# GpSimd splits of late q and k, first transfers, second layer norm and dummy matmuls in an eight-core audio tower

## What was changed

- `place`, its cast and its semaphore move: the cast goes to the start of the second layer norm block.
- The first piece of x is loaded as four transfers of one sequence each (both shifts), ahead of the vectors `tokv`; TensorE waits for the weights alone, ScalarE for the vectors.
- q and k of all four sequences stay in `whole`. In the first block only sequences one and two are split; those of three and four are split by GpSimd in attention, in nine steps a sequence, two steps after the row maxima's split in each of the first nine half rounds. The multiplication by 0.25 becomes a step of its own.
- VectorE's LSTM preparation is left out of attention's first sequence and doubled in its third.
- Dummy matmuls: 3 + 2 + 3 are added around the last turns of attention, 4 + 2 removed at the start of the second layer norm, and 16 become 4 before the LSTM.
- The Gelu table is loaded ahead of attention's last two copies, the Tanh table at the end of the second layer norm; its `square(1)` comes ahead of the Sqrt table, `square(0)` ahead of `gelu(3)`.

```diff
-                sp.dma_start(tokw[:, :, :], tok_w).then_inc(s_tok, 16)
+                sp.dma_start(tokw[:, :, :], tok_w).then_inc(s_tokw, 16)
+                for i in range(2):
+                    sp.dma_start(X[0:D, i * T_IN:(i + 1) * T_IN], x[:, i * T_IN:(i + 1) * T_IN]).then_inc(s_x[0], 16)
+                    sp.dma_start(X[D:2 * D, i * T_IN:(i + 1) * T_IN], x[:, i * T_IN + 1:(i + 1) * T_IN + 1]).then_inc(s_x[0], 16)
                 sp.dma_start(tokv[:, :], tok_v).then_inc(s_tok, 16)
-                for i in range(PIECES):
+                for i in range(1, PIECES):
...
-                pe.wait_ge(s_tok, 32)
+                pe.wait_ge(s_tokw, 16)
...
-                        pe.wait_ge(s_x[n // (B_ALL // PIECES)], 32)
+                        pe.wait_ge(s_x[n // (B_ALL // PIECES)], 64 if n == 0 else 32)
...
+        whole = [[sb(f"whole_{'qk'[j]}{i}", [C, T], on=attn_scope) for i in range(B)] for j in range(2)]
+        EARLY = 2
...
                 for n in range(B):
                     gelu(n, 0)
+                    if 1 <= n <= EARLY:
+                        cast_rest(n - 1)
                     gelu(n, 1)
-
-                    act.wait_ge(s_ge[1], n + 1)
-                    nc.scalar.activation(parts[1][n][:, 0, :], qs[1][n % 2][:, :], ACT.Copy).then_inc(s_kc, 1)
+                    if n < EARLY:
+                        cast_k(n)
                     gelu(n, 2)
-
-                    act.wait_ge(s_kr, 2 * n + 1)
-                    nc.scalar.activation(parts[1][n][:, 1, :], rest[1][n % 2][:, :], ACT.Copy).then_inc(s_kc, 1)
...
-                for n in range(B):
-                    k, pa, r = qs[1][n % 2], parts[1][n], rest[1][n % 2]
+                for n in range(EARLY):
+                    k, pa, r = qs[1][n], parts[1][n], rest[1][n % 2]
...
                 for n in range(B + 1):
-                    if n < B:
+                    if n < EARLY:
                         split_q(n)
                     if n >= 1:
                         copy_v(n - 1)
...
-                for n in range(2, B):
-
+                for n in range(EARLY, B):
+
+                    sp.wait_ge(s_late, LATE_STEPS * (n - EARLY + 1))
                     sp.wait_ge(s_av, (n - 1) * HALVES * NCH)
...
+                    if step == 0:
+                        nc.gpsimd.tensor_tensor(q[:, :], q[:, :], quarter[:, 0:1].broadcast_to([C, T]), ALU.mult).then_inc(s_late, 1)
+                    if step == 1:
+                        nc.gpsimd.tensor_tensor(pq[:, 0, :], q[:, :], ones, ALU.mult).then_inc(s_late, 1)
+                    if step == 2:
+                        nc.gpsimd.tensor_tensor(r[:, :], q[:, :], pq[:, 0, :], ALU.subtract).then_inc(s_late, 1)
+                    if step == 3:
+                        nc.gpsimd.tensor_tensor(pq[:, 1, :], r[:, :], ones, ALU.mult).then_inc(s_late, 1)
+                    if step == 4:
+                        nc.gpsimd.tensor_tensor(pq[:, 2, :], r[:, :], pq[:, 1, :], ALU.subtract).then_inc(s_late, 1)
...
                     for h in range(HALVES):
                         split(n, h, h % 2)
+                        g = n * HALVES + h
+                        for i in range(2 * g, min(2 * g + 2, LATE_STEPS * (B - EARLY))):
+                            late_part(i)
...
                 for k in range(NCH):
                     times_v(B - 1, HALVES - 1, k, 1)
+                pe.wait_ge(s_max, 4 * B * HALVES)
+                keep_clock(s_bank[0], 3)
                 turn(2 * B - 1)
+                keep_clock(s_bank[0], 2)
                 turn_back(2 * B - 1)
+                keep_clock(s_bank[0], 3)
...
+                nc.scalar.preload_act_table(ACT.Gelu)
                 take_o(2 * B - 1)
                 store_o(2 * B - 1)
...
-                        set_up_lstm(dve, n, h)
+                        for part in ((), (0,), (1, 2), (3,))[n]:
+                            set_up_lstm(dve, part, h)
...
-                keep_clock(4)
                 wo(0)
                 wo(1)
-                keep_clock(2)
                 wo(2)
...
-                nc.scalar.preload_act_table(ACT.Gelu)
...
-                for n in range(B):
-                    gelu(n)
+                gelu(0)
+                gelu(1)
+                gelu(2)
                 square(0)
+                gelu(3)
+                square(1)
                 nc.scalar.preload_act_table(ACT.Sqrt)
-                square(1)
                 root(0)
...
                 for n in range(1, B):
                     copy_rstd(n)
+                nc.scalar.preload_act_table(ACT.Tanh)
...
             def _(dve):
+                nc.vector.tensor_copy(place[:, :], const(K_PLACE)[0:BROWS, :]).then_inc(s_pl, 1)
...
-            ENTRY_FILL = 16
+            ENTRY_FILL = 4
...
-                nc.scalar.preload_act_table(ACT.Tanh)
...
-                nc.vector.tensor_copy(place[:, :], const(K_PLACE)[0:BROWS, :]).then_inc(s_pl, 1)
```

More of the change, by code:

```diff
@@ L118, in audio_tower @@
         bp = sb("bp", [BROWS, GATES], bf16)
+        place = sb("place", [BROWS, C], bf16)
+        s_pl = sem("place_ready")
         w_sel = sb("w_sel", [C, 3, S])
@@ L178, in audio_tower @@
             cps = [ps(f"conv{i}", on=p) for i in range(4)]
-            s_tok, s_par, s_eps = sem("conv_weights_loaded"), sem("params_loaded"), sem("eps_set")
+            s_tokw, s_tok, s_par, s_eps = sem("conv_weights_loaded"), sem("conv_vectors_loaded"), sem("params_loaded"), sem("eps_set")
             s_x = [sem(f"x_loaded{i}") for i in range(PIECES)]
@@ L251, in _ @@
             def _(act):
-                act.wait_ge(s_tok, 32)
+                act.wait_ge(s_tok, 16)
                 def seq(n, par):
@@ L313, in audio_tower @@
             sd = sb("ln1_sd", [CH, B, 2, NCH], on=p)
-            qs = [[sb(f"qkv{j}{i}", [C, T], on=p) for i in range(2)] for j in range(3)]
+            qs = whole + [[sb(f"v{i}", [C, T], on=p) for i in range(2)] * 2]
             rest = [[sb(f"rest{j}{i}", [C, T], on=p) for i in range(2)] for j in range(2)]
@@ L373, in turn_v @@
                     for c in range(NCH):
-                        last = nc.tensor.transpose(vtp[0:CH, c * C:(c + 1) * C], qs[2][n % 2][:, c * CH:(c + 1) * CH], ident)
+                        last = nc.tensor.transpose(vtp[0:CH, c * C:(c + 1) * C], qs[2][n][:, c * CH:(c + 1) * CH], ident)
                     last.then_inc(s_vt, 1)
@@ L422, in gelu @@
                     act.wait_ge(s_pr[j], n + 1)
-                    if n >= 2:
-                        act.wait_ge((s_split, s_kr, s_vt)[j], (4 * (n - 1), 2 * (n - 1), n - 1)[j])
-                    nc.scalar.activation(qs[j][n % 2][:, :], pq[j][:, 0:T], ACT.Gelu, bias=ab[:, j:j + 1]).then_inc(s_ge[j], 1)
+                    if j == 2 and n >= 2:
+                        act.wait_ge(s_vt, n - 1)
+                    nc.scalar.activation(qs[j][n][:, :], pq[j][:, 0:T], ACT.Gelu, bias=ab[:, j:j + 1]).then_inc(s_ge[j], 1)
                 for n in range(B + 2):
@@ L435, in _, with cast_k, cast_rest @@
                         copy_rstd(n - 2)
+                def cast_k(n):
+                    act.wait_ge(s_ge[1], n + 1)
+                    nc.scalar.activation(parts[1][n][:, 0, :], qs[1][n][:, :], ACT.Copy).then_inc(s_kc, 1)
+                def cast_rest(n):
+                    act.wait_ge(s_kr, 2 * n + 1)
+                    nc.scalar.activation(parts[1][n][:, 1, :], rest[1][n % 2][:, :], ACT.Copy).then_inc(s_kc, 1)
                 for n in range(B):
                     gelu(n, 0)
+                    if 1 <= n <= EARLY:
+                        cast_rest(n - 1)
                     gelu(n, 1)
-                    act.wait_ge(s_ge[1], n + 1)
-                    nc.scalar.activation(parts[1][n][:, 0, :], qs[1][n % 2][:, :], ACT.Copy).then_inc(s_kc, 1)
+                    if n < EARLY:
+                        cast_k(n)
                     gelu(n, 2)
-                    act.wait_ge(s_kr, 2 * n + 1)
-                    nc.scalar.activation(parts[1][n][:, 1, :], rest[1][n % 2][:, :], ACT.Copy).then_inc(s_kc, 1)
             @block.gpsimd
@@ L476, in split_q @@
                 def split_q(n):
-                    q, pa, r = qs[0][n % 2], parts[0][n], rest[0][n % 2]
+                    q, pa, r = qs[0][n], parts[0][n], rest[0][n % 2]
                     dve.wait_ge(s_ge[0], n + 1)
@@ L510, in _ @@
             def _(sp):
-                for n in range(2):
+                for n in range(EARLY):
                     sp.wait_ge(s_split, 4 * n + 1)
@@ L535, in audio_tower @@
             ri = sb("ri", [CH, 2 * HEADS], on=p)
+            late_rest, quarter = sb("late_rest", [C, T], on=p), sb("quarter", [C, 1], on=p)
+            s_quarter, s_late, LATE_STEPS = sem("quarter_set"), sem("late_parts"), 9
             of = sb("of", [CH, 2, C], on=p)
@@ L576, in split, with late_part @@
                     nc.gpsimd.tensor_tensor(mp[m][:, 2, :], nr[:, :], mp[m][:, 1, :], ALU.subtract).then_inc(s_sp, 1)
+                def late_part(i):
```

(27 more changed lines are left out.)

## The computation

```python
# x: (32, 500, 64); T = 496 after the convolution over 5 taps
y = relu(einsum('btk,ok->bto', windows(x), W) + b)
y = (y - mean) * rsqrt(var + eps) * gamma + beta        # mean, var over batch and time
n = layernorm(y)
q, k, v = (gelu(n @ Wj.T + bj) for j in "qkv")          # 8 heads of 16
y = y + gelu(softmax(q @ k.T / 4) @ v @ Wo.T + bo)
x_t = layernorm(y)                                      # LSTM of 496 steps, 4 modules
# a step: logits = [h, c, x_t] @ W_sel.T + b_sel; s = argmax(logits)
# g = x_t @ W_ih[s].T + h @ W_hh[s].T + b; c, h from the four gates of g
return y + h_of_all_steps
```

## The kernel as it stood

| what | value |
|---|---|
| median of 3 runs (lowest to highest) | 1445.57 us (1445.06 to 1450.93) |
| profiled execution: time, span of its slowest core | 1440.36 us, 1438.5 us |
| spans of the eight cores | 1428.7 to 1438.5 us |
| PE, ACT, DVE, POOL busy | 1404.1, 702.7, 627.0, 67.0 us |
| first convolution matmul | at 7.61 us |
| first matmul of the layer norm block | at 87.50 us |
| first matmul of attention | at 123.77 us |
| first matmul of the second layer norm block | at 258.90 us |
| first LSTM matmul (first of its block) | at 279.45 us |

### Its profile

How to read it: one execution, slowest core, us unless ns; L and a number is a source line. 1 busy time by engine, 2 the same in 40 slices (tenths; PEclk the granted TensorE clock), 3 DMA queues, 4 the chain that set the end, 5 groups by cost and what they waited for, 6 DMA issues and landing times.

```text
span 1438.5 us, 84392 instructions; the slowest of 8 cores (1428.7 to 1438.5 us)
## 1 busy us (share of the span) xinstructions
PE 1404.1 (98%) x38076; PEld 1139.4 (79%) x38076; DVE 627.0 (44%) x2775; ACT 702.7 (49%) x3734; POOL 67.0 (5%) x172
## 2 busy tenths in 40 slices
PE   7988999899999999999999999999999999999999
PEld 3344666588888888888888888888888888888887
DVE  1237776244444444444444444444444444444443
ACT  2245777444444444444444444444444444444444
POOL 5003222000000000000000000000000000000000
PEclk9999999999999999999999999999999999999998
DMA  9307330000000000000000000000000000000000
GB/s 217 98 12 75 44 44 2 1 5 4 6 5 6 4 6 4 6 5 6 5 6 5 6 5 6 4 6 4 6 4 6 4 6 4 6 4 6 5 6 5
DMA packets 13540, 23.85 MB, mean 17 GB/s; under 512 B 2284, under 2 KB 10620, under 8 KB 12924
## 3 DMA queue, kind: packets, MB, share of 16 engines
q1 hardware_dynamic: 13180, 18.44, 7.3%
HBM read 11.32 MB, written 1.02 MB: 9 GB/s over the span
## 4 chain that ended last, share of the span: by engine, by line
issue 74%; PE 5%; POOL 1%; POOLq 0%; DVE 0%; ACT 0%; DVEq 0%
PE g_ig L1036 1%; PE g_lf L1056 1%; PE cr L1111 1%; POOL ob L987 1%; PE g_lf L1036 1%; PE g_o L1043 0%; PE g_lf L1050 0%; PE g_ig L1005 0%; PE g_o L1062 0%; PE fill L994 0%; PE g_lf L1005 0%; PE g_o L1012 0%; PE g_ig L998 0%; PE g_o L998 0%; POOLq L930 0%
## 5 line engine op out<-in xcount | busy, mean ns | idle before, releaser
L1036 PE MATMUL g_ig<-wh,hs 128*16 128x128 f32 (+3 forms) x7920 | 314.0, 274 | 0.2
L1149 DVE TENSOR_SCALAR sel<-kc,behind 128x32 f32<-128x32 f32 x495 | 119.5, 241 | 433.8 <-ACT over L1122 433.8
L1122 ACT ACTIVATE over<-g_lf 128x4 f32<-128x4 f32 x495 | 85.9, 174 | 349.0 <-PE g_lf L1036 349.0
L1036 PE MATMUL g_lf<-wh,hs 128*16 128x68 f32 (+3 forms) x7920 | 216.0, 224 | 2.0 <-issue 1.6
L1111 PE MATMUL cr<-c,sel 128*128 128x64 f32 x988 | 215.5, 300 | 0.3 <-issue 0.3
L1043 PE MATMUL g_o<-wh,hs 128*16 128x128 f32 (+3 forms) x3960 | 204.5, 274 | 0.0
L1036 PEld LDWEIGHTS g_ig<-wh,hs 128*16 128x16 f32 (+3 forms) x7920 | 201.1, 100 | 2.2 <-issue 1.0
L1133 ACT ACTIVATE tc<-g_lf 128x4 f32<-128x4 f32 x496 | 86.0, 173 | 212.8 <-PE g_lf L1056 212.8
L1056 PEld LDWEIGHTS g_lf<-sel,vv 128*64 128x64 f32 x1980 | 105.8, 135 | 66.1 <-DVE sel L1149 28.0
L1126 ACT ACTIVATE tig<-g_ig 128x128 f32<-128x128 f32 x496 | 137.6, 277 | 38.5 <-PE g_ig L1036 5.1
L1111 PEld LDWEIGHTS cr<-c,sel 128*128 128x128 f32 x988 | 147.3, 188 | 9.2 <-issue 0.4
(11 more groups left out here) (157 smaller groups left out, 1856.7 us busy)
## 6 DMA issues: line engine op xcount, KB each, us to landing
X<-x_dram SPq DMA_DIRECT2D x31, 250.0 KB, 11.3
q_stack<-parts SPq DMA_DIRECT2D x24, 124.0 KB, 4.9
k_stack<-parts SPq DMA_DIRECT2D x24, 124.0 KB, 7.0
wx<-w_ih_dram SPq DMA_DIRECT2D x1, 1040.0 KB
wh<-w_hh_dram SPq DMA_DIRECT2D x1, 1040.0 KB
out_dram<-ob SPq DMA_DIRECT2D x15, 64.0 KB, 1.6
kc<-consts_dram SPq DMA_DIRECT2D x1, 338.0 KB, 18.9
aw<-attn_w_dram SPq DMA_DIRECT2D x1, 256.0 KB, 18.7
```

Of the source, the lines that this page charges most:

```text
L1036: last = nc.tensor.matmul(bank[32 * s:32 * s + m, 0:n], hs[:, at:at + m], wh[:, s, half_cols(cols, half)], start=False, stop=True, skip_gr ...
L1149: nc.vector.tensor_scalar(sel[tt][:, :].rearrange("p (s w) -> p s w", s=S)[:, :, ROW * nxt:ROW * (nxt + 1)], const(K_PICK)[:, ROW * tt:ROW ...
```

## Forecast, written ahead of the run

The prediction took most of the time to be the LSTM's unchanged chain of 496 steps, with gains only in the stages before. 4.1 + 2.6 + 3.1 = 9.8 us off 1445.57 gave 1436 us, range 1431 to 1442.

## Measured

The kernel now needs 0.53% less time.

| what | before | after |
|---|---|---|
| median, first comparison (6 runs each) | 1447.24 us | 1440.21 us |
| ratio after to before, 95% interval | | 0.9947 (0.9932 to 0.9962) |
| profiled execution: time, span of its slowest core | 1440.36, 1438.5 us | 1436.18, 1434.4 us |
| PE, ACT, DVE, POOL busy | 1404.1, 702.7, 627.0, 67.0 us | 1400.2, 700.5, 620.9, 81.6 us |

By the ratio the change took 1447.24 x 0.0053 = 7.7 us off (interval 5.5 to 9.8): faster by half a per cent, where 9.8 us were forecast. The predicted 1436 us lies 4 us under the median, and the range of 1431 to 1442 holds it.

A forecast was written before the change was run, and what follows sets the result against it.

The forecast's parts named there:

- the first block gives 4.1 us: First block's end: without the late sequences' splits, transfer issue ends at 119.3 us; attention starts near 119.6, not 123.77.
- GpSimd has room for two late steps a half round: Attention: two late steps take 2.3 us and fit into GpSimd's 2.90 us idle of a 3.98 us half round.
- the prediction's second margin: Attention: the row maxima's split has about as much slack again before its reader.
- The rival: Attention: GpSimd steps take twice 1.12 us beside VectorE, costing about 15 us, time near 1451 us; chance of slower 0.04.
- attention loses nothing: Attention: the added GpSimd steps are counted as costing nothing, at most 1 us lost.
- the second layer norm gives 2.6 us: Second layer norm's start: dummy matmuls of 1.86 and 0.59 us go; the new order of squares may give 0.2.
- the LSTM entry gives 3.1 us: Before the LSTM: twelve of 16 dummy matmuls give 2.7 us, moved cast 0.4; up to 1 us less if clock falls.
- the smaller first transfers give nothing: Kernel's start: last transfer of the first piece is issued some 0.8 us later, but transfers are smaller; counted zero.

The follow-up runs named there:

- the first pair: Profiles of the kernel before and the changed kernel, taken at different times: profiled executions of 1440.36 us before and 1436.18 us after.
- the late split alone: Kernel before with only q and k of sequences three and four split by GpSimd during attention, VectorE's LSTM preparation moved with it: ratio 0.9971 (0.9959 to 0.9983).
- all the rest alone: Changed kernel with all four sequences split in the first block as before, LSTM preparation in its old order: ratio 0.9948 (0.9932 to 0.9965).
- the second pair: Kernel before and changed kernel, both without edit, profiled on one chip: medians 1442.20 us before and 1432.64 after, ratio 0.9918 (0.9891 to 0.9944).

## Afterwards

### Why the prediction was right, and where its terms missed

**Main cause.** The change is faster because the LSTM starts 7.4 to 8.2 us earlier (mean of the cores, in two pairs of profiles), and the LSTM itself is untouched. With both kernels profiled on one chip its loop took 1146.9 us before and 1146.2 after. In the first pair it took 1144.8 before and 1152.1 after, but five more profiles of kernels with all or part of the change had 1144.7 to 1146.2, so the loop's length does not follow the code. The split of q and k moved into attention gives 2.9 us; attention's end, the second layer norm and the LSTM's entry give 5.0; attention gives 0.3 back. With the late split alone the time fell by 4.2 us, with all the rest alone by 7.5 (the cores' mean span by 2.8 and 4.8 us); the ratios 0.9971 and 0.9948 multiply to 0.9919, and the whole change measured 0.9947 and 0.9918 in two comparisons. The forecast sum of 9.8 us was 1.6 to 2.4 us above what the stages gave; the time of 1440.21 us still fell into the range of 1431 to 1442.

**Step: the first block gives 4.1 us, as the issue of 24 transfers sets its new end. Too large, 2.9.** The splits of sequences three and four did hold the end, and removing them brought the gain. But the step took it that only the transfers came next. In the changed kernel the last issue ends at 119.71 us and eight dummy matmuls behind the last v transposes end at 120.39, attention starting 0.30 us later. With six of 12 dummy matmuls ahead of those transposes taken out, attention came 0.6 us earlier (median of the cores 32.64 in place of 33.23 us from the block's start; in two other runs of the same block 32.98 and 33.09). Two smaller parts: there 0.55 or 0.69 us passed, by core, from the last issue to the next block's first matmul, where 0.3 had been taken from a row in which TensorE itself was last; and the issue's end was read on one core, 31.8 us after the block's start, where the mean of the cores was 31.9 before and 32.1 after (32.2 in both kernels of the second pair). The issuing itself did not change: a transfer every 0.63 to 0.65 us in both kernels, by core.

**Step: GpSimd has room for two late steps a half round. Right in the outcome, but read in the wrong sequence.** GpSimd was idle for 2.90 of 3.98 us in attention's second sequence, and the steps took 1.01 to 1.12 us each, 2.1 us a pair. But they run in the first sequence, whose first half rounds are shorter. In the kernel before GpSimd idled only 1.55 us between the first two of them:

```profile
129.47 0.20 POOL L570 TENSOR_TENSOR mp<-nm,one 124x4 bf16<-124x4 f32 x1 [1.55 <-DVE nm L740]
```

There the two steps did not fit. In the kernel after, the row maxima are ready at 123.70 + 2.61 = 126.31 us, and GpSimd starts to split them 0.6 us later, with no idle time ahead of it:

```profile
123.70 2.61 DVE L795 TENSOR_REDUCE nm<-s 124x1 f32<-124x496 f32 x4
...
126.93 0.20 POOL L588 TENSOR_TENSOR mp<-nm,one 124x4 bf16<-124x4 f32 x1
```

On every core four splits started 0.15 to 0.6 us after their maxima, where 0.08 us is usual. The slack ahead of the split's reader, the prediction's second margin, took this up (1.0 us was left in the half round shown): attention's first two sequences kept their length to 0.02 us. The rival, steps twice as long beside VectorE at a cost of about 15 us, did not come about. In the first block, where VectorE splits q at the same time, such a step of GpSimd took up to 1.54 us and VectorE's subtraction 1.48 us in place of 0.68; in the kernel before VectorE's cast, which reads one operand, took 1.22 us there in place of 0.57. The Trainium skill, "GPSIMD Engine Reference", section "Key points", has GpSimd sharing its SBUF interfaces with VectorE, with contention for VectorE instructions that run in a 2-port perf mode or have two SBUF inputs. The 1.48 us agree, and so does the quiet beside row maxima, which read one operand from PSUM.

**Step: attention loses nothing. Missed by 0.3 us.** 0.13 us go in the third sequence, where VectorE now does two parts of the LSTM's preparation. The windows view of that sequence (window, length, busy of PE, PEld, DVE, ACT, POOL, then PEclk), before and after, shows VectorE's 22.72 us become 26.05:

```profile
193.45:225.30 31.85, 30.37 (x398) 19.78 (x396) 22.72 (x47) 23.06 (x45) 6.75 (x32) 1.00 0.44 50
```

```profile
190.50:222.40 31.90, 30.37 (x397) 19.78 (x396) 26.05 (x75) 22.96 (x45) 7.65 (x32) 1.00 0.41 50
```

The other 0.16 us is the Gelu table, loaded between the last exponential and the last copy of the output: the load of 1.28 us holds that copy back to 0.23 us behind the product that it reads, where it had been 0.07. The delay stayed when the dummy matmuls around it were taken out.

**Step: the second layer norm gives 2.6 us, from two rows of dummy matmuls. Near in sum (2.2 and 2.4 in the two pairs) by luck, wrong in its parts.** The four dummy matmuls of 1.86 us were read on a core whose TensorE ran at half clock there. The windows view of the kernel before at the start of that block, on core 5 and on core 1:

```profile
258.90:262.20 3.30, 3.30 (x7) 1.62 (x8) 0.00 (x0) 1.26 (x2) 0.00 (x0) 0.57 0.00 0
...
258.50:261.80 3.30, 3.25 (x11) 1.65 (x12) 0.65 (x1) 2.48 (x3) 0.00 (x0) 1.00 0.00 0
```

and of the kernel after, on core 6:

```profile
256.30:259.60 3.30, 3.26 (x8) 1.42 (x9) 1.51 (x3) 1.64 (x3) 0.00 (x0) 1.00 0.03 5
```

Before, four of the eight cores fell to 1.2 GHz there. On core 5 TensorE had been busy 2.21 of the 4.50 us ahead; on core 1, which stayed at 2.4 GHz, 2.25 of 4.50. From attention's last store to the first gelu the four cores at 1.2 GHz took 3.9 to 4.2 us, the others 2.6, and all cores after the change 2.0. So the step is worth 2.0 us on one kind of core and 0.6 on the other. The rest came from the order of squares, table load and gelus, taken at 0.2 us and measured, with the two dummy matmuls in between, at 0.9. With the eight new dummies at attention's end no core of 32 lost the clock there, in four profiles; without them 10 of 32 did: four and five in the two profiles of before, none with the late split alone, one with just these dummies taken out of the changed kernel. That the dummies are what keeps it rests on this one core. In that run every core's first Wo product came 0.2 us earlier and the one core lost 2.8 us, so that on the mean of the cores they about pay for themselves, and what they spare is the core that would come last.

**Step: the LSTM entry gives 3.1 us. Right, 2.8.** Twelve dummy matmuls fewer gave 2.6 us, the moved cast and table 0.2 where 0.4 was forecast. The clock did not fall: the block began at full clock.

**Step: the smaller first transfers give nothing. Open, and they may give a little.** The first convolution matmul started at 7.46 us before and 7.58 after in one pair, 7.64 and 7.20 in the other; in a third group of runs, on one chip, at 7.58 with the old first transfers and at 7.41, 7.15 and 7.19 with the new (means of the cores). Within one chip the new ones were always earlier, by 0.2 to 0.4 us, but single cores scatter by more.

**What stays open.** The time is that of the slowest core, and the comparisons gave 7.7 and 11.8 us for the same change (their intervals, 5.5 to 9.8 and 8.1 to 15.7, overlap), where the stages of the mean core gave 7.4 and 8.2. Some of it is that half-clock cores, often the slowest, gain 1.4 us more than others. The rest was not isolated. Nor was what made the changed kernel's loop 7 us longer in the first comparison, in all five of its runs that count (mean span 1431.8 to 1433.5 us, against 1425.6 to 1426.4 in the second). For the kernel before, the spans of only one run of that comparison are known (mean 1432.5), so that the closeness of 7.7 us to the 7.4 of the stages proves little; the cause rests on the comparison on one chip and on the two halves measured alone.

### What to carry to other kernels

Price the removal of a block's last chain by what then ends last on every engine, dummy work of TensorE included; a chain is worth only the distance to the next end. Read short stages on all cores before a row is put into a sum: a row of one core can hold a clock that half of the cores do not have. Steps moved onto an idle engine are free as long as they fit between two of its turns, or the reader of the delayed turn has slack: look at the turns in which they will run. GpSimd steps were undisturbed beside VectorE's reductions out of PSUM, and stretched, with VectorE's own, beside its splits in SBUF.

### What the runs showed of the hardware

The LSTM's steps are not all alike. On every core the median step takes 2.29 us, but in the first pair of profiles 31 to 76 of the 495 are over 0.1 us longer, 9 to 21 us in all, and this sum makes up nearly all of the difference in loop length between cores and executions (11.7 us in the first profile of before, 18.5 in the first of after, on average; 13.9 and 13.4 in the pair on one chip). One of them, in the timeline of the kernel after, TensorE alone:

```profile
773.35 0.28 PE L1111 MATMUL g_lf<-sel,uu 128*64 128x4 f32 x4
...
773.49 0.26 PE L1117 MATMUL g_o<-sel,to 128*64 128x4 f32 x2
774.62 0.19 PEld L1117 LDWEIGHTS g_o<-sel,to 128*64 128x64 f32 x2 [0.96 <-issue]
774.62 0.28 PE L1117 MATMUL g_o<-sel,to 128*64 128x4 f32 x2 [0.87 <-issue]
```

Two of four matmuls of one line run, and the other two come a microsecond later, with nothing that the profile shows them waiting for. The profile page's transfer queues have the likely reason, the fetching of the instructions themselves:

```profile
q8 instruction: 299, 4.90, 1.5%
```

These packets have 16,384 bytes each, and in the loop one starts every 4.1 us (median). On the eight cores of that profile, in 418 steps over 0.15 us too long, TensorE resumes 1.26 to 1.59 us (10th to 90th percentile, by core) after such a packet's end: 96% of them lie between 1.2 and 1.7 us behind one, where of instants drawn at random 13% do. This points to waits for instructions; as no experiment took them away, it is argued from the trace and not shown. The Trainium skill, "Runtime: NRT & Kernel Launch", section "Instruction fetch mechanics", says that the instruction memory is refilled in blocks of 16 KiB and calls the cost of crossing one "mostly hidden": the size agrees with the trace, and here the part that would not be hidden is 9 to 21 us, 0.8 to 1.8% of the loop, on average as large as the gain of this change or larger.
